# Rotary embedding without swapped projections, in a fused attention and mixture-of-experts layer

## The diff under test

The columns of Wq and Wk (and their biases) are put in another order: the first components of all pairs on partitions 0 to 63, the second ones on 64 to 127, and in each half the four groups of heads interleaved. The swapped copies of Wq and Wk are gone. VectorE makes the sine product in two instructions of 64 partitions each, which read one half of the projection in PSUM and write the other half of the result. The tables of cosines, sines and masks follow the new order, and the DMAs that stack a group read every fourth partition in place of 32 adjacent ones.

```diff
-                def rope_mul(n, wait, bank_, done):
+                def rope_cos(n, wait):
 
                     f = i + 2
                     dve.wait_ge(wait, f + 1)
                     if n == 0 and (f >= 1):
                         dve.wait_ge(lo_ok, f)
-                    dve.scalar_tensor_tensor(rc[:, n, :], ps[:, PM + bank_, 0:S], bcol[:, 2 * n:2 * n + 1],
+                    dve.scalar_tensor_tensor(rc[:, n, :], ps[:, PM + n, 0:S], bcol[:, n:n + 1],
                                              rope[:, 0, :], op0=ALU.add, op1=ALU.mult)
-                    dve.scalar_tensor_tensor(rs[:, n, :], ps[:, PM + bank_, S:2 * S], bcol[:, 2 * n + 1:2 * n + 2],
-                                             rope[:, 1, :], op0=ALU.add, op1=ALU.mult).then_inc(done, 1)
+
+                def rope_sin(n, half):
+
+                    h = P // 2
+                    there, here = slice(half * h, half * h + h), slice(h - half * h, P - half * h)
+                    ins = dve.scalar_tensor_tensor(rs[there, n, :], ps[here, PM + n, 0:S], bcol[here, n:n + 1],
+                                                   rope[here, 1, :], op0=ALU.add, op1=ALU.mult)
+                    if half:
+                        ins.then_inc((rq_ok, rk_ok)[n], 1)
...
                 reduce(2); reduce(3)
                 if front and not front_first:
-                    rope_mul(0, q_ok, 0, rq_ok)
+                    rope_cos(0, q_ok); rope_sin(0, 0); rope_sin(0, 1)
                 reduce(4)
                 if front and not front_first:
-                    rope_mul(1, k_ok, 1, rk_ok)
+                    rope_cos(1, k_ok); rope_sin(1, 0); rope_sin(1, 1)
                 reduce(5); reduce(6); reduce(7)
...
                 def project(n, bank_, done):
-                    for s, w in enumerate((wraw[:, 2 * n, :], wraw[:, 2 * n + 1, :])):
-                        last = mm(ps[:, PM + bank_, s * S:(s + 1) * S], w, xnT[:, :], start=True, stop=True)
-                    last.then_inc(done, 1)
+                    mm(ps[:, PM + bank_, 0:S], wraw[:, n, :], xnT[:, :], start=True, stop=True).then_inc(done, 1)
...
                         sp.dma_start(QK[32 * r:32 * r + 32, pf, :, g, :].bitcast(F32),
-                                     flat[32 * g:32 * g + 32, q:k + 1:k - q, :].bitcast(F32)).then_inc(qk_ok[g], 16)
+                                     flat[g:P:G, q:k + 1:k - q, :].bitcast(F32)).then_inc(qk_ok[g], 16)
```

More of the change, by code:

```diff
@@ L68, in layer_kernel @@
         cst = sb("cst", [P, C_ALL])
-        wraw = sb("wraw", [P, 6, D])
+        wraw = sb("wraw", [P, 4, D])
         wg = sb("wg", [P, NE])
-        bcol = sb("bcol", [P, 5])
+        bcol = sb("bcol", [P, 3])
         brow = sb("brow", [P, D])
@@ L259, in _ @@
             sp.dma_start(cst[:, :], const).then_inc(cst_ld, 16)
-            sp.dma_start(wraw[:, 0:4, :], w_att[:, 0:4 * D].rearrange("p (n d) -> p n d", n=4)).then_inc(wqk_ld, 16)
+            sp.dma_start(wraw[:, 0:2, :], w_att[:, 0:2 * D].rearrange("p (n d) -> p n d", n=2)).then_inc(wqk_ld, 16)
             sp.dma_start(bcol[:, :], b_cols).then_inc(bcol_ld, 16)
             load_tokens(1)
-            sp.dma_start(wraw[:, 4:6, :], w_att[:, 4 * D:6 * D].rearrange("p (n d) -> p n d", n=2)).then_inc(ld, 16)
+            sp.dma_start(wraw[:, 2:4, :], w_att[:, 2 * D:4 * D].rearrange("p (n d) -> p n d", n=2)).then_inc(ld, 16)
             sp.dma_start(brow[:, :], bo.rearrange("(o d) -> o d", o=1).broadcast_to([P, D])).then_inc(ld, 16)
@@ L675, in _ @@
             dve.wait_ge(bcol_ld, 16)
-            dve.tensor_scalar(bv_wide, ones, bcol[:, 4:5], None, ALU.mult).then_inc(bv_ok, 1)
+            dve.tensor_scalar(bv_wide, ones, bcol[:, 2:3], None, ALU.mult).then_inc(bv_ok, 1)
             steps = [0]
@@ L871, in iteration @@
                 if front_first:
-                    rope_mul(0, q_ok, 0, rq_ok)
-                    rope_mul(1, k_ok, 1, rk_ok)
+                    for n, ready in enumerate((q_ok, k_ok)):
+                        rope_cos(n, ready); rope_sin(n, 0); rope_sin(n, 1)
                     if i == -2:
@@ L1161, in values @@
                     for a in range(TT):
-                        last = mm(ps[:, PM, a * P:(a + 1) * P], xnT[:, a * P:(a + 1) * P], wraw[:, 4, :],
+                        last = mm(ps[:, PM, a * P:(a + 1) * P], xnT[:, a * P:(a + 1) * P], wraw[:, 2, :],
                                   start=True, stop=True)
@@ L1166, in values @@
                         pe.wait_ge(bv_ok, 1)
-                        mm(ps[:, SA, 0:D], bv_wide, wraw[:, 5, :], start=True, stop=True).then_inc(bw_ok, 1)
+                        mm(ps[:, SA, 0:D], bv_wide, wraw[:, 3, :], start=True, stop=True).then_inc(bw_ok, 1)
                 def rows_0():
@@ L1204, in output @@
                     for a in range(TT):
-                        last = mm(ps[:, PM, a * P:(a + 1) * P], attT[:, a * P:(a + 1) * P], wraw[:, 5, :],
+                        last = mm(ps[:, PM, a * P:(a + 1) * P], attT[:, a * P:(a + 1) * P], wraw[:, 3, :],
                                   start=True, stop=True)
@@ L1388, in constants @@
     for p in range(P):
-        a = ang[:, (p % DH) // 2]
+        a = ang[:, p // G % (DH // 2)]
         c[p, C_ROPE:C_ROPE + S] = np.cos(a)
-        c[p, C_ROPE + S:C_ROPE + 2 * S] = np.sin(a) if p % 2 else -np.sin(a)
+        c[p, C_ROPE + S:C_ROPE + 2 * S] = np.sin(a) if p < P // 2 else -np.sin(a)
         c[p, C_IDENT + p] = 1.0
@@ L1394, in constants @@
             if p < KA:
-                c[p, C_MASK + g * J + p % 32 // DH] = 1.0
+                c[p, C_MASK + g * J + p % 16 // (DH // 2)] = 1.0
             elif (p - KA) // (2 * J) == g:
@@ L1409, with paired @@
     from concourse.bass_utils import run_bass_kernel_spmd
-    def swapped(a):
+    def paired(a):
         a = np.asarray(a)
-        return a.reshape(a.shape[:-1] + (a.shape[-1] // 2, 2))[..., ::-1].reshape(a.shape)
-    w_att = np.concatenate([np.asarray(L0_attn_Wq), swapped(L0_attn_Wq), np.asarray(L0_attn_Wk),
-                            swapped(L0_attn_Wk), np.asarray(L0_attn_Wv), np.asarray(L0_attn_Wo)], axis=1)
-    b_cols = np.stack([np.asarray(L0_attn_bq), swapped(L0_attn_bq), np.asarray(L0_attn_bk), swapped(L0_attn_bk),
-                       np.asarray(L0_attn_bv)], axis=1)
+        a = a.reshape(a.shape[:-1] + (G, J, DH // 2, 2))
+        return np.moveaxis(a, (-1, -3, -2, -4), (-4, -3, -2, -1)).reshape(a.shape[:-4] + (-1,))
+    w_att = np.concatenate([paired(L0_attn_Wq), paired(L0_attn_Wk), np.asarray(L0_attn_Wv), np.asarray(L0_attn_Wo)], axis=1)
+    b_cols = np.stack([paired(L0_attn_bq), paired(L0_attn_bk), np.asarray(L0_attn_bv)], axis=1)
     w1 = np.concatenate([np.asarray(L0_ffn_Ws1)[None], np.asarray(L0_ffn_We1)])
```

## The computation

```python
def apply_rope(x, rope):
    x1 = x[..., ::2]
    x2 = x[..., 1::2]
    ang = rope[..., ::2]
    c, s = (jnp.cos(ang), jnp.sin(ang))
    o1 = x1 * c - x2 * s
    o2 = x1 * s + x2 * c
    return jnp.stack((o1, o2), axis=-1).reshape(x.shape)
...
q = (x @ Wq + bq).reshape(B, S, H, Dh).transpose(0, 2, 1, 3)
k = (x @ Wk + bk).reshape(B, S, H, Dh).transpose(0, 2, 1, 3)
v = (x @ Wv + bv).reshape(B, S, H, Dh).transpose(0, 2, 1, 3)
q = apply_rope(q, rope)
k = apply_rope(k, rope)
scores = jnp.einsum('bhqd,bhkd->bhqk', q, k) / math.sqrt(Dh)
attn = jax.nn.softmax(scores, axis=-1)
```

## The kernel as it stood

| | us |
|---|---|
| median of 3 runs | 518.13 (517.62 to 519.33) |
| the profiled execution | 517.29 |
| its span | 515.5 |
| TensorE matmul busy | 476.6 (92%) |
| VectorE busy | 374.8 (73%) |
| ScalarE busy | 300.4 (58%) |
| GpSimd busy | 346.2 (67%) |

### Profiler output for the unedited kernel

One profiled execution on the slowest core, in us unless ns is written; L12 is line 12 of the kernel. 1 busy time (PEld: TensorE's weight loads), 2 busy tenths in 40 slices (PEclk: granted clock), 3 DMA queues, 4 the chain that ended last, 5 costly groups with the idle time before them and its releaser, 6 DMA issues. The chain is left out here.

```text
span 515.5 us, 11910 instructions
## 1 busy us (share of the span) xinstructions
PE 476.6 (92%) x3711; PEld 376.1 (73%) x3711; DVE 374.8 (73%) x919; ACT 300.4 (58%) x738; POOL 346.2 (67%) x567
## 2 busy tenths in 40 slices
PE   4589999999999999999999699598999999999994
PEld 3346777777777777777777466357999999999663
DVE  5388688888888788887888888246766568767446
ACT  2115668767776886787687468333555555555310
POOL 4695887688678767777885406777777277067771
PEclk9659999999999999999999899789999999999998
DMA  5442154323223322634232001113444455344532
GB/s 156 100 105 53 41 173 139 91 64 96 58 70 75 94 60 59 208 95 125 65 71 52 18 2 40 40 53 97 132 143 134 123 139 141 91 133 124 153 94 76
DMA packets 55917, 48.73 MB, mean 95 GB/s; under 512 B 7345, under 2 KB 50481, under 8 KB 55857
## 3 DMA queue, kind: packets, MB, share of 16 engines
q1 hardware_dynamic: 51760, 39.58, 28.4%
q0 software_dynamic: 4096, 8.40, 5.6%
HBM read 16.36 MB, written 17.43 MB: 66 GB/s over the span
## 5 line engine op out<-in xcount | busy, mean ns | idle before, releaser
L795 DVE TENSOR_REDUCE MX<-ps 128x2 f32<-128x512 f32 x256 | 169.4, 686 | 48.1 <-PE ps L1075 45.8
L513 ACT ACTIVATE PR<-ps 128x512 f32<-128x512 f32 x256 | 147.6, 601 | 65.1 <-PE ps L1093 63.5
L1075 PE MATMUL ps<-KZ,QK 96*128 96x512 f32 x256 | 119.3, 472 | 12.5 <-DVE MX L795 7.9
L1093 PE MATMUL ps<-QK,KZ 128*128 128x256 f32 x512 | 114.2, 307 | 0.5 <-ACT PR L513 0.4
L1093 PEld LDWEIGHTS ps<-QK,KZ 128*128 128x128 f32 x512 | 91.1, 191 | 29.9 <-issue 18.1
L389 POOL DMA_INDIRECT PR<-ys,SLOT x64 | 63.3, 990 | 42.8 <-DMA ys<-late 23.3
L1337 PE MATMUL ps<-tok,VX 128*128 128x128 f32 x680 | 90.0, 275 | 2.1 <-DVE VX L988 2.0
L420 POOL TENSOR_SCALAR KZ<-QK,cst 128x256 fp32r<-128x256 f32 x192 | 89.4, 488 | 0.0
L1337 PEld LDWEIGHTS ps<-tok,VX 128*128 128x128 f32 x680 | 82.6, 192 | 2.8 <-DVE VX L988 2.8
L373 POOL DMA_INDIRECT xs<-XN,SLOT x64 | 63.1, 986 | 19.5 <-issue 19.5
L1044 PE MATMUL ps<-PR,VX 128*32 128x256 f32 x1024 | 74.2, 385 | 1.3 <-ACT PR L513 0.9
(11 more groups left out here) (118 smaller groups left out, 636.6 us busy)
## 6 DMA issues: line engine op xcount, KB each, us to landing
QK<-HL SPq DMA_DIRECT2D x192, 64.0 KB, 2.0
HL<-xs SPq DMA_DIRECT2D x27, 192.0 KB
ys<-late SPq DMA_DIRECT2D x27, 192.0 KB
xs<-XF SPq DMA_DIRECT2D x8, 512.0 KB, 3.5
up_raw<-in_w_up SPq DMA_DIRECT2D x9, 256.0 KB, 2.9
out<-X SPq DMA_DIRECT2D x8, 256.0 KB, 2.9
QK<-QK SPq DMA_DIRECT2D x16, 96.0 KB, 2.2
xs<-XF SPq DMA_DIRECT2D x3, 448.0 KB, 3.9
```

Source lines behind the costliest of these rows:

```text
L513: act.activation(PR[:, h % 8, :, :], ps[:, SB + (pb + h) % 3, :].rearrange("p (a t) -> p a t", a=TT), ACT.Exp, scale=SCALE).then_inc(ex_ok, 1)
L795: dve.tensor_reduce(MX[:, qt, 2 * hp:2 * hp + 2], ps[:, SA + u % 2, :].rearrange("p (h k) -> p h k", h=2), op=ALU.max, axis=AX.X).then_inc ...
L1075: mm(ps[:, SA + u % 2, :], QK[0:KA, pa, 0, g, qt * P:(qt + 1) * P], KZ[0:KA, pa, g, j:j + 2, :], start=True, stop=True).then_inc(sa_ok, 1)
L1093: last = mm(ps[:, SB + (pb + h) % 3, kt * S:(kt + 1) * S], KZ[:, pb, g, j, kt * P:(kt + 1) * P], QK[:, pb, 0, g, :], start=True, stop=True)
```

## Timing with the edit

New time over old: 1.0485, so slower.

The changed kernel takes 544.16 us (540.48 to 546.43, 4 runs) against 518.73 us of the kernel before (517.62 to 519.51, 4 runs): a ratio of 1.0485, 95% interval 1.041 to 1.056. It is 25 us slower. Its profiled execution took 542.01 us, with a span of 540.2 us against 515.5.

A forecast was written before the change was run, and what follows sets the result against it. The prediction took TensorE's once-per-batch wait for VectorE's path of maxima and products as the bound: 14 x 0.8 = 11.2 us added to 518.1 gave 529.3 us; it predicted 528 us, range 521 to 533, slower 0.83.

The forecast's parts named there:

- TensorE's 0.9 us per batch buys nothing: Between units 3 and 5, four removed projections save TensorE some 0.9 us, absorbed by its wait; rival 506 us, faster 0.10.
- nothing on the path waits for a projection: On VectorE's path from the maximum of unit 2 to unit 5, the first product begins right behind unit 3's maximum.
- A half-width product costs the step of 0.40 us, as its length is 256 elements: On VectorE, each 64-partition sine product costs 0.40 us, the step between products, as time follows 256 elements per partition.
- 14 x 0.8 = 11.2 us: In fourteen batches of this shape, the two added products lengthen the path by 2 x 0.40 = 0.8 us each.
- TensorE would not regain the time: Behind the wait, TensorE leads again and VectorE idles 23.6 us in 160 us; backlog doesn't grow, lost time stays lost.
- The prologue cancels: In the prologue, the two batches there about cancel and add nothing to the sum.

## Afterwards

### Why the prediction named the right path and less than half of the loss

**The main cause.** A unit is one of the 16 score matmuls of a batch with its row maximum; unit 7 can start on TensorE only when VectorE has taken the maximum of unit 5. In each of fourteen batches VectorE gets there by the maxima of units 2 to 5 with the rotary products between them, and TensorE waits for it. The change lengthens VectorE's products from 0.80 to 1.50 us per projection, and a batch from 17.83 to 19.09 us. With the same number of products but all of them on 128 partitions, in place, a batch took 18.41 us. So about half of a batch's loss, 0.58 us, is the two added instructions net of what the shorter projections give back, and the other 0.68 us is overlap lost because the products change their start partition.

In the whole kernel the second part weighs far more. With all products on 128 partitions the kernel took 523.14 us, 4.5 us more than the kernel before beside it; the other 21 us came only with products that start on other partitions. Between the traces of these two changed kernels 15.2 us lie in thirteen batches (252.27 against 237.08 us), of which 5.9 us came as two of the batches ran partly at the lower TensorE clock, and 4.6 us lie ahead of these batches and behind them.

**What was forecast.** That the halved projections are absorbed by TensorE's wait and the added product lengthens VectorE's path, so that the kernel gets slower: right. The forecast was 528 us, added up to 529.3 us with a range of 521 to 533 us; measured were 544.16 us. The steps:

- *TensorE's 0.9 us per batch buys nothing.* Nearly so. With one sine product of full width (no exchange of halves) and the halved projections, a batch took 17.62 us: 0.21 us gained of TensorE's 0.9 us. The statement that nothing on the path waits for a projection was too strong: before, the queries' first product came 1.33 us behind the start of the maximum of unit 2 and without the second projection 1.20 us, and the maximum of unit 5, which waited for its score matmul, was held up by another 0.08 us.
- *A half-width product costs the step of 0.40 us, as its length is 256 elements.* This is the step that failed. The step of 0.40 us was read between two products that both began on partition 0, where the second starts 0.08 us before the first has ended. In the change each half reads or writes from another start partition than what was ahead of it, and all three steps, to the first half, to the second and to the maximum behind it, are 0.49 to 0.52 us. With each half read and written on the same 64 partitions, the low half followed after 0.39 us, the high one after 0.48 us. A projection costs 0.70 us more, not 0.40 us. Where the added product does cost 0.40 us, with three products on all 128 partitions, the kernel took 523.14 us, inside the forecast range.
- *14 x 0.8 = 11.2 us.* Per batch the true sum is 2 x 0.70 - 0.21 = 1.2 us against 1.26 us measured. Over the thirteen batches between the third and the last of GpSimd's additions of cosine and sine products, the trace has 15.6 us of it, in place of 13 x 0.8 = 10.4 us: 5.2 us of the miss.
- *Left out: TensorE's clock.* The prediction foresaw that TensorE would not regain the time but put its clock at nothing. Idling 1.87 us per batch, it ran two of these batches partly at 1.2 GHz, 2.97 us each, and again behind the last batch. In the traced execution these 5.9 us weigh as much in the miss as the mis-sized products. With TensorE given the removed projections back and the products untouched, idling fell to 1.16 us per batch, behind the fourth addition all batches stayed at the full clock, and the kernel took 539.61 us. So the clock comes on top of the path and is not the main cause, as that kernel is still 21 us slower than before. That the idling brings the lower clock is not shown: nine batches of the change idle as long and keep the full clock.
- *The prologue cancels.* Not quite: the third addition started 1.1 us later, although the stretch of some 24 us ahead of it had a mean clock of 1.00 against 0.56 before. Behind the last addition the kernel took another 2.1 us more, which was not in the sum; how much of either the products cost stays open.

The Trainium skill, page "VectorE: DVE Perf Modes", section "Two Vector instructions with no wait between them", gives a rule, called a model there: a VectorE instruction starts only once all earlier ones have finished if one of its inputs, or its output, starts in another group of 32 partitions than the input last read from, or the output last written to, the same memory. The traces agree: by it all three instructions behind the cosine product are held in the change (0.49 to 0.52 us), none is with three full-width products (0.39 to 0.40 us), and with the halves in place the low half is not held, the high half and the maximum are, and so is the next cosine product, which came after 0.73 us in place of 0.61 us.

What stays open: how many batches run at the lower clock in an execution. The changed kernel's times spread from 540.48 to 546.43 us, and only one of these executions, of 542.01 us, was traced. The mean granted clocks go with the times: 0.967 in the two shorter ones, 0.955 and 0.953 in the two longer ones, which suggests that the lower clock costs more in the median execution than in the traced one.

### What to carry to other kernels

Before a matmul is traded for a vector instruction, look for the one wait in the period where the bound engine waits for the vector engine: here 0.70 us added to it for each of two projections made a batch 1.26 us longer, and 0.9 us taken from TensorE ahead of it gave back 0.21 us. Price an added instruction by a neighbour whose operands start on the same partitions; where it starts elsewhere, count a full duration for it, and for the instruction behind it if that has to go back (here 0.49 to 0.52 us in place of 0.40 us). Where TensorE newly idles, look at its granted clock too: in one trace of the change the lower clock added 5.9 us.

### What the runs showed that I had not expected

- In these traces neighbouring VectorE products overlap by 0.08 us when all operands start where the last ones did, and not otherwise; returning to partition 0 is paid by an instruction that was not changed at all (the maximum, 0.52 us behind the high half), and with the halves read and written in place by the one behind that too (0.73 against 0.61 us).
- TensorE with more work did not make the kernel slower, and probably made it faster: 539.61 us with useless projections, 544.16 us without (each beside its own runs of the kernel before, 1.0389 with an interval of 1.0362 to 1.0415 against 1.0485 with 1.041 to 1.056; the intervals overlap slightly, so the gain is not sure).
- The clock fell in different ways: two separate batches at a mean of 0.85 in the change, five batches in a row at a mean of 0.92 with the halves in place, where TensorE idled 1.81 us per batch.
